# Copies in another order, slot fills on GpSimd, and a written-out MoE tail in a two-layer attention and MoE kernel

### What does this kernel compute?

```python
x = x + xattn0(layernorm(x), ctx)   # 16 heads of 64, context of 96 features, output projection
x = x + moe(layernorm(x))           # 8 experts, top 2 of the softmax of the gate, all experts computed:
                                    #   h = x @ W1[e].T + b1[e]; a, b = split(h); g = a * sigmoid(b)
                                    #   out += (g @ Wo.T + bo) * comb[e]
x = x + xattn1(layernorm(x), layernorm(ctx))  # 16 heads of 8, softmax over 256 keys
x = x + ffn1(layernorm(x))          # SwiGLU of 352, activations and weights rounded to a grid of 127 steps
```

### Which lines change?

In the routing stage ScalarE's copies are put in another order, with those for the weights, context, values and keys beside or behind the tile's own copies, and the exponential of the gate at the head of the step. The fills of `k_mask` and `q_mix` go from ScalarE to GpSimd and two steps earlier. VectorE centres tile i-2 before it adds tile i-1, and its keys' low halves come after the routing arithmetic, which begins one step earlier. The loop has one step less.

In the MoE four maxima go into the last four tiles, into another bank. What follows the last tile is written out for each engine in place of the loop over four empty tiles: VectorE adds the last two experts' outputs, four maxima lie among the last projections and normalisations, and ScalarE has an exponential of one column ahead of them. The maxima lead the scores by 12 steps instead of 14, and the shift by 7 instead of 8. The experts' projections use one bank instead of two.

```diff
-        ROUTE_AT = LAG_GATE + 4
+        ROUTE_AT = LAG_GATE + 3
-        W1_AT, BIAS_AT, ZC_AT, V_AT, K_AT, FILL_AT = 3, 5, 8, 12, 13, 9
+        W1_AT, BIAS_AT, ZC_AT, V_AT, K_AT, FILL_AT = 3, 5, 8, 12, 13, 7
...
             @block.scalar
...
-                    if FILL_AT <= i < FILL_AT + 2 * GT:
-                        n = i - FILL_AT
-                        act.wait_ge(rows_ones, 4)
-                        act.wait_ge(o_t_done, 8)
-                        fill = slot_fill[:, n % 2, :].bitcast(F32)
-                        nc.scalar.activation(k_mask[:, n % 2, n // 2, :].bitcast(F32), fill.to_broadcast([P, N // 2]),
-                                             ACT.Copy).then_inc(slots_filled, 1)
-                    if FILL_AT + 4 <= i < FILL_AT + 4 + GT:
-                        act.wait_ge(w1t_done, W1_UNITS)
-                        nc.scalar.activation(q_mix[:, i - FILL_AT - 4, :].bitcast(F32), zero[:, 0:1].to_broadcast([P, N // 2]),
-                                             ACT.Copy).then_inc(slots_filled, 1)
...
             @block.gpsimd
...
+                    if FILL_AT <= t < FILL_AT + 2 * GT:
+                        n = t - FILL_AT
+                        pool.wait_ge(rows_ones, 4)
+                        pool.wait_ge(o_t_done, 8)
+                        fill = slot_fill[:, n % 2, :].bitcast(F32)
+                        nc.gpsimd.tensor_copy(k_mask[:, n % 2, n // 2, :].bitcast(F32),
+                                              fill.to_broadcast([P, N // 2])).then_inc(slots_filled, 1)
+                    if FILL_AT + 4 <= t < FILL_AT + 4 + GT:
+                        pool.wait_ge(w1t_done, W1_UNITS)
+                        nc.gpsimd.memset(q_mix[:, t - FILL_AT - 4, :].bitcast(F32), 0.0).then_inc(slots_filled, 1)
...
-        h_bank, mt_bank, q_bank, y2_bank = banks[0:4], banks[4], banks[5], banks[6:8]
+        h_bank, mt_bank, q_bank, y2_bank = banks[0:4], banks[4], banks[5], banks[6]
...
-        LEAD_MAX, LEAD_SHIFT, LAG_PV, LAG_Y, LAG_YT, LAG_FINISH = 14, 8, 5, 8, 10, 11
+        LEAD_MAX, LEAD_SHIFT, LAG_PV, LAG_Y, LAG_YT, LAG_FINISH = 12, 7, 5, 8, 10, 11
...
+        BEFORE_TAIL, AFTER_TAIL = -LEAD_MAX + 4, -LEAD_MAX + 8
+        def max_home(s):
+            return yt_bank if s < 4 else max_bank[s % 2]
+        def maximum_at(r):
+            return NT - 4 <= r < NT
...
             @block.tensor
...
+                        if maximum_at(r) and e == AT_MAXIMUM:
+                            step(0, r - NT + 4 - LEAD_MAX)
...
+                def tail():
+                    second_back(NT - 3)
+                    step(0, BEFORE_TAIL)
+                    query(B - 2)
+                    mixes_back(NT - 1)
+                    step(0, BEFORE_TAIL + 1)
+                    project(NT - 1)
+                    step(0, BEFORE_TAIL + 2)
+                    second_back(NT - 2)
+                    step(0, BEFORE_TAIL + 3)
+                    second_back(NT - 1)
+                    query(B - 1)
...
             @block.scalar
...
+                def tail():
+                    second_out(NT - 3)
+                    query_high(B - 2)
+                    mixes_out(NT - 1)
+                    nc.scalar.activation(y_inv[:, 0, 0, 0:1], ident[:, 0:1], ACT.Exp)
+                    for s in range(BEFORE_TAIL, AFTER_TAIL):
+                        step(0, s)
+                    second_out(NT - 2)
+                    second_out(NT - 1)
+                    query_high(B - 1)
...
             @block.vector
...
+                def tail():
+                    dve.wait_ge(glu_ready, NT * E)
+                    nc.vector.tensor_tensor(glu[:, E - 2, :], glu[:, E - 2, :], glu[:, E - 1, :], ALU.add).then_inc(last_mixed, 1)
+                    add_experts(NT - 2)
+                    dve.wait_ge(last_mixed, 1)
+                    dve.wait_ge(mixed, (NT - 1) * MIXES + 3)
+                    nc.vector.tensor_tensor(mix[:, (NT - 1) % 2, :], mix[:, (NT - 1) % 2, :], glu[:, E - 2, :],
+                                            ALU.add).then_inc(last_mixed, 1)
+                    spread(NT - 2)
+                    step(0, BEFORE_TAIL)
+                    query_low(B - 2)
+                    add_experts(NT - 1)
+                    spread(NT - 1)
+                    normal(NT - 2)
+                    step(0, BEFORE_TAIL + 1)
+                    normal(NT - 1)
+                    step(0, BEFORE_TAIL + 2)
+                    step(0, BEFORE_TAIL + 3)
+                    query_low(B - 1)
...
-                tiles_and_steps(tile, step, U + LAG_Z3 + 1)
+                for r in range(NT):
+                    tile(0, r)
+                tail()
+                for s in range(AFTER_TAIL, U + LAG_Z3 + 1):
+                    step(0, s)
```

More of the change, by code:

```diff
@@ L809, in _ @@
                                                  bank[:, :].rearrange("p (c q) -> p c q", c=4), ACT.Copy).then_inc(o_t_read, 1)
[L810 to L814, removed]
+                    n = (i - ROUTE_AT - 1) // 4
+                    if i == ROUTE_AT + 1 + 4 * n and 0 <= n < GATES:
+                        four = slice(4 * n, 4 * n + 4)
+                        act.wait_ge(logits_shifted, n + 1)
+                        nc.scalar.activation(prob[:, four, :], logits[:, four, :], ACT.Exp,
+                                             scale=1.0 / W_SCALE).then_inc(prob_ready, 1)
                     if i == BIAS_AT + 1:
@@ L823, in _ @@
                         nc.scalar.activation(k_arr[C:C + 1, :], side_bank[1][C:C + 1, 0:D], ACT.Copy).then_inc(bias_read, 1)
[L824 to L839, removed]
-                    if FILL_AT <= i < FILL_AT + 2 * GT:
-                        n = i - FILL_AT
-                        act.wait_ge(rows_ones, 4)
-                        act.wait_ge(o_t_done, 8)
-                        fill = slot_fill[:, n % 2, :].bitcast(F32)
-                        nc.scalar.activation(k_mask[:, n % 2, n // 2, :].bitcast(F32), fill.to_broadcast([P, N // 2]),
-                                             ACT.Copy).then_inc(slots_filled, 1)
-                    if FILL_AT + 4 <= i < FILL_AT + 4 + GT:
-                        act.wait_ge(w1t_done, W1_UNITS)
-                        nc.scalar.activation(q_mix[:, i - FILL_AT - 4, :].bitcast(F32), zero[:, 0:1].to_broadcast([P, N // 2]),
-                                             ACT.Copy).then_inc(slots_filled, 1)
+                    if 0 <= i - W1_AT < W1_UNITS:
+                        n = i - W1_AT
+                        act.wait_ge(w1t_done, n + 1)
+                        nc.scalar.activation(w1t_hi[:, 512 * n:512 * n + 512], side_bank[0][:, :], ACT.Copy,
+                                             scale=W_SCALE).then_inc(w1t_hi_ready, 1)
                     if i == LAG_PROJECT:
@@ L866, in _ @@
                         nc.scalar.activation(logits[:, t, :], g_bank[:, 0:E], ACT.Copy).then_inc(logits_read, 1)
[L867 to L872, removed]
+                    if 0 <= i - ZC_AT < NT // 4:
+                        n = i - ZC_AT
+                        act.wait_ge(zct_done, n + 1)
+                        nc.scalar.activation(zc_t[0:C, 512 * n:512 * n + 512], side_bank[1][0:C, :],
+                                             ACT.Copy).then_inc(zct_read, 1)
+                    if 0 <= i - V_AT < NT // 4:
+                        n = i - V_AT
+                        act.wait_ge(v1_done, n + 1)
+                        nc.scalar.activation(v1[:, 4 * n:4 * n + 4, :],
+                                             side_bank[1][:, :].rearrange("p (t d) -> p t d", t=4),
+                                             ACT.Copy).then_inc(v1_read, 1)
+                    if 0 <= i - K_AT < NT // 4:
+                        n = i - K_AT
+                        act.wait_ge(k_done, n + 1)
+                        nc.scalar.activation(k_hi[:, 512 * n:512 * n + 512], side_bank[0][:, :],
+                                             ACT.Copy).then_inc(k_hi_ready, 1)
             @block.gpsimd
@@ L930, in _ @@
                                                        ALU.subtract).then_inc(wgt_lo_ready, 1)
+                    t = i - LAG_Z
+                    if 0 <= t < NT:
+                        dve.wait_ge(rs1, t + 1)
+                        wait(dve, z1t_done, t - 1)
+                        nc.vector.tensor_scalar(z1[:, t % 2, 0:D - 1], xres[:, t, 0:D - 1], mv[:, t, 0:1],
+                                                rstd[:, t:t + 1], ALU.subtract, ALU.mult).then_inc(z1_ready, 1)
                     t = i - LAG_PROJECT
@@ L994, in _ @@
                                                     ALU.subtract, ALU.mult).then_inc(zc_ready, 1)
+                    n = (i - ROUTE_AT) // 4
+                    stage = (i - ROUTE_AT) % 4
+                    if 0 <= n < GATES - 1 or n == GATES - 1 and stage == 0:
+                        route_tiles(dve, n, stage)
                     if 0 <= i - K_AT < NT // 4:
@@ L999, in _ @@
```

(172 more changed lines are left out.)

22 lines of the change are left out of this document (4 added, 18 removed).

### What did one profiled run look like?

The page is one execution under the profiler, slowest core; times in us unless marked ns, Lnnn a source line. Parts: engine busy times, 40 slices in busy tenths (PEclk is TensorE's granted clock), DMA queues, the critical chain, the costliest instruction groups (busy, mean ns, idle before and its releaser), DMA issues. The chain is left out here.

```text
span 587.3 us, 15587 instructions
## 1 busy us (share of the span) xinstructions
PE 508.8 (87%) x5609; PEld 326.6 (56%) x5610; DVE 471.3 (80%) x1154; ACT 405.9 (69%) x867; POOL 314.1 (53%) x380
## 2 busy tenths in 40 slices
PE   2786999999999996899973899999979999999623
PEld 2343788888888885888951345555523333333313
DVE  1996899999999993467656878888877999997777
ACT  3682899999999996346663355655616888888843
POOL 1631788888888888445210388888853111113121
PEclk9895999999999999699995999999956999999776
DMA  9100000000012110000000530000000000000001
GB/s 216 39 0 1 7 6 3 8 4 18 20 50 67 51 48 15 2 1 1 2 0 6 64 41 15 15 18 17 19 5 10 12 10 2 3 3 2 0 1 73
DMA packets 13695, 12.84 MB, mean 22 GB/s; under 512 B 5099, under 2 KB 11254, under 8 KB 13398
## 3 DMA queue, kind: packets, MB, share of 16 engines
q1 hardware_dynamic: 13622, 11.88, 8.6%
HBM read 7.55 MB, written 1.05 MB: 15 GB/s over the span
## 5 line engine op out<-in xcount | busy, mean ns | idle before, releaser
L473 POOL TENSOR_TENSOR p_lo<-p,p_hi 128x512 f16<-128x512 f32 x128 | 147.8, 1157 | 38.1 <-ACT p L445 33.4
L1553 DVE TENSOR_REDUCE neg_max<-wide 128x2 f32<-128x512 f32 x128 | 84.2, 684 | 4.2 <-PE wide L1214 2.3
L1394 ACT ACTIVATE arena_v<-wide 128x512 f32<-128x512 f32 x128 | 76.3, 599 | 15.2 <-PE wide L1234 12.7
L443 ACT ACTIVATE p_hi<-wide 128x512 f16<-128x512 f32 x128 | 76.5, 597 | 12.0 <-PE wide L392 7.9
L487 DVE TENSOR_REDUCE neg_max<-wide 128x4 f16<-128x1024 f32 x64 | 78.3, 1224 | 5.3 <-PE wide L370 1.0
L1366 ACT ACTIVATE arena_v<-wide 128x256 f32<-128x256 f32 x128 | 49.0, 384 | 44.4 <-PE wide L1176 30.8
L445 ACT ACTIVATE p<-wide 128x512 f32<-128x512 f32 x128 | 77.0, 602 | 0.0
L1515 DVE SCALAR_TENSOR_TENSOR arena_o<-arena_v,gate,wide 128x256 f32<-128x256 f32 x128 | 59.4, 479 | 13.6 <-ACT arena_v L1366 9.1
L411 PE MATMUL wide<-arena_v,p_hi 128*128 128x65 f16 x512 | 54.7, 195 | 4.3 <-POOL p_lo L473 4.1
L1214 PE MATMUL wide<-arena_o,arena_v 64*128 64x256 f16 x256 | 53.3, 296 | 3.7 <-DVE neg_max L1553 3.1
L1174 PE MATMUL wide<-arena_v,zt_halves 128*128 128x512 f16 x128 | 49.5, 387 | 7.6 <-PEq L706 4.6
(11 more groups left out here) (294 smaller groups left out, 1350.5 us busy)
## 6 DMA issues: line engine op xcount, KB each, us to landing
shift_rows<-neg_max_t SPq DMA_DIRECT2D x128, 0.5 KB
arena_v<-in_f_w SPq DMA_DIRECT2D x8, 256.0 KB, 3.0
arena_o<-ctx_halves SPq DMA_DIRECT2D x12, 128.0 KB
arena_v<-arena_o SPq DMA_DIRECT2D x96, 16.0 KB
xres<-in_x SPq DMA_DIRECT2D x1, 1024.0 KB, 8.8
out<-xres SPq DMA_DIRECT2D x4, 256.0 KB, 2.2
arena_o<-in_ctx_t SPq DMA_DIRECT2D x1, 768.0 KB, 6.0
arena_v<-in_ctx_tok SPq DMA_DIRECT2D x4, 192.0 KB, 2.5
```

What stands on the lines that cost most here:

```text
L443: nc.scalar.activation(p_hi[:, s % RING, cols], score_bank[s % 2][:, cols], ACT.Exp, scale=SCALE0)
L473: nc.gpsimd.tensor_tensor(p_lo[:, s % RING, cols], p32[:, s % 2, cols], p_hi[:, s % RING, cols], ALU.subtract).then_inc(lo_ready, 1)
L1394: nc.scalar.activation(p1[:, s % RING1, :], score_bank[s % 2][:, :], ACT.Exp, scale=SCALE1).then_inc(p1_ready, 1)
L1553: nc.vector.tensor_reduce(neg_max1[:, g, QT * j:QT * j + QT], max_bank[s % 2][:, :].rearrange("p (q k) -> p q k", q=QT), AX.X, ALU.max, ne ...
```

### What were the times without the change?

| | before |
|---|---|
| time, median of 3 runs | 586.09 us (584.37 to 589.83) |
| time of the profiled execution | 589.03 us |
| its span in the profile | 587.3 us |
| TensorE matmul busy | 508.8 us, 87% |
| VectorE busy | 471.3 us, 80% |
| ScalarE busy | 405.9 us, 69% |
| GpSimd busy | 314.1 us, 53% |
| granted TensorE clock, mean | 0.92 of full speed |

### Faster or slower?

The edit cost 16.3% of the run time.

The changed kernel takes 682.75 us (median of four runs, 680.94 to 684.48) against 586.55 us for the kernel before (median of four as well): a ratio of 1.163, 95% interval 1.157 to 1.170. It is 96 us slower where 11 us less were forecast.

The account below looks back on a forecast made before the run. It took the end of the routing stage to be bound by a chain across engines, not by one of them. Its terms, -6 + 1 - 4.5 - 0.8 - 1, came to about -11 us: 575 us, range 567 to 581.

Parts of the forecast that it names:

- 6 us off the end of the routing stage: End of routing stage: fills on GpSimd take 8.4 us from ScalarE's part of the chain, of which 6 us are gained.
- Its fear that a fill would need 2.5 us on GpSimd: Routing stage: each GpSimd fill needs 2.5 us, so the reciprocal roots behind two of them come late in every step.
- 1 us for four maxima in tiles that TensorE bounds: MoE's last tiles: four maxima moved there cost TensorE 0.2 to 0.3 us each, +1 us.
- 5.3 us off the MoE tail: Last expert product to first score: six fewer maxima, -4.5 us; table load before the first exponential issued early, -0.8 us.
- 1 us off the second attention: Second attention: two more maxima ride in steady steps and the run-out without maxima is two steps shorter, -1 us.
- Its case for a slower kernel: Slow GpSimd fills, and scores waiting for shift rows, 0.4 us x 32, give back both gains: 588 us; chance of slower 0.03.

### Why was the prediction wrong?

The main cause: the lead (the number of steps by which a maximum is issued ahead of the score that uses it) of 12 instead of 14 put each score of the second attention on the same 64 rows of TensorE as the maximum issued beside it. Before, the two lay on different halves and mostly started within 0.01 us of each other; now they ran in turn, and the clock, which falls to 1.2 GHz between the last expert product and the first score in either kernel, did not come back. From the first score to the last the stage took 204.1 us instead of 98.4. With the leads of 12 and 7 alone put into the kernel before, it took 691.39 us instead of 586.75; with the leads kept in the changed kernel and only the order of the maxima within each four swapped, so that they fall into the other half, it took 575.16 us.

Point by point:

- The prediction had 6 us off the end of the routing stage, with the fills moved to GpSimd. The first expert product came at 313.42 instead of 321.40 us: 8.0 us. No run separates the fills from the new order of the copies and the loop that is one step shorter. Its fear that a fill would need 2.5 us on GpSimd did not come true: a fill took 1.03 to 1.19 us there and a zero fill 0.95 us, and each was done before the next step's reciprocal root (0.57 us) could start.
- It had 1 us for four maxima in tiles that TensorE bounds. The tiles, from first to last expert product, took 104.9 us instead of 103.3: 1.7 us.
- It had 5.3 us off the MoE tail, 4.5 for six maxima fewer and 0.8 for the earlier table load. From the last expert product (418.36) to the first score (429.94) were 11.6 us instead of 18.0: 6.4 us.
- It had 1 us off the second attention, since two more maxima ride in steady steps and the run-out without maxima is shorter. This is the step that failed. It counted the lead as a number of maxima and took for granted that a maximum costs a step the same wherever it stands; it had no term for the rows that a score and a maximum share, and none for the clock. The stage took 204.1 us from first to last score instead of 98.4: 105.7 us more. With the halves kept apart at the same lead of 12 it took 97.3 us, the 1 us that was forecast.
- Its case for a slower kernel was also about the lead, but by scores that wait for their shift row, 0.4 us in each group of four. No such wait is in the trace of the changed kernel (0.0 us of idle time before the scores), and with the same shorter lead and the maxima in the other half the kernel was 2.0% faster than before.

Without that one step the sum was right: with the halves apart the change takes 575.16 us against a forecast of 575, and with the old leads put back 577.46 us. That it agrees this closely is in part luck: the terms as measured, 8.0, 6.4 and (with the halves apart) 1.1 us off and 1.7 us on, make 13.8 us and not the forecast's 11, and the profiled execution of the kernel before, from which they are read, was itself some 2.5 us above the median (589.03 against 586.55 us).

The 106.8 us between the stage as it became (204.1) and with the halves apart (97.3) have two parts, by one run in which the slow order was kept but 32 matmuls of 128 rows were put ahead of the first score. They took 9.2 us, the clock was at 2.4 GHz behind them and stayed, and the stage took 115.3 us. So 88.8 us are the price of the clock, and 18.0 us what running in turn still costs. The last is rather some 22 us, by an estimate: the 97.3 us include 7.9 us at 1.2 GHz, taken here at half their length, and the 115.3 us include none. That run as a whole took 603.55 us.

What could have been read beforehand: in the timeline of the kernel before, nearly every score and a maximum stand at the same start within 0.01 us, each on 64 of 128 rows. That pair is held together by a lead of 14, and by no lead that is a multiple of four. The trace also showed the clock at 1.2 GHz at the first score (442.65) and back at 2.4 only from about 452, in the second attention itself: the stage had to win its clock back, and did so with pairs.

The Trainium skill, page "TensorE: Matmul & The Clock Gate", section "What's actually happening", has the clock throttled by default and released by activity of TensorE. The trace of the changed kernel does not bear that out as it stands: 200.00 us busy out of 200 at 1.2 GHz. In the runs in which pairs ran side by side the clock came back 6 to 9 us after the first score, and in the run with 32 matmuls ahead of the scores it did so while these ran.

What stays open is which property of the pairs and of those 32 matmuls brings the clock back. With the maxima taken over all 128 rows but still in turn with scores of 64 the clock stayed at 1.2 GHz (717.58 us), but there the matmuls also started 0.32 us apart instead of 0.21, so the rows alone were not tested. The split into 88.8 and 18.0 us, the run with 717.58 us and the one with 691.39 us rest on one run each.

### What carries over to other kernels?

Before a software pipeline's lead is changed, look at which rows of TensorE the operations use that the lead brings together: a lead chosen by an integer may hold a pairing that nowhere stands in the code. If two streams use half the array each, make the pairing explicit in the order, so that the lead is free (here it gave the best of all times, 575.16 us). And a stage that starts at the low clock has to be read for what brings the clock back, since a TensorE that is busy without a gap can stay at half speed to the end of the stage.

### What did the runs show of the hardware that was not expected?

- A dense stream of 64-row matmuls, with the products with the values (128 rows) between them, kept TensorE busy for 200 us at 1.2 GHz, and the same stream kept 2.4 GHz for 112 us when it had been reached before: which of the two levels the stage ran at depended, in these two runs, on how it began.
- Matmuls of 64 rows x 256 columns on different halves mostly start together; on the same half they follow after 0.21 us at 1.2 GHz and 0.11 us at 2.4 GHz. Of 64 and 128 rows in turn they follow after 0.32 to 0.33 us at 1.2 GHz, and the kernel that has them was 35 us slower than the changed one (717.58 against 682.75).
- GpSimd's fill of 128x1024 in 1.03 to 1.19 us (median 1.10) was nearly as fast as ScalarE's 1.05 us, though its addition of 128x512 took 1.27 us.
